# A recurrent layer with routed experts on eight cores: the gate projections interleaved with the other work in another order

**Trace summary.** The page is one execution under the profiler, slowest core; times in us unless marked ns, Lnnn a source line. Parts: engine busy times, 40 slices in busy tenths (PEclk is TensorE's granted clock), DMA queues, the critical chain, the costliest instruction groups (busy, mean ns, idle before and its releaser), DMA issues.

```text
span 1672.6 us, 28253 instructions; the slowest of 8 cores (1648.6 to 1672.6 us)
## 1 busy us (share of the span) xinstructions
PE 1430.6 (86%) x8148; PEld 757.8 (45%) x8148; DVE 545.9 (33%) x897; ACT 635.0 (38%) x1021; POOL 428.8 (26%) x384
## 2 busy tenths in 40 slices
PE   1388877868785799999999999999989999999960
PEld 1234333424333456666666666665434444444420
DVE  2366564666662200000000000000045455555556
ACT  5345485423333444444444444443022222222222
POOL 1010110122322411010110101001146566666663
PEclk9998787789896899999999999999999999999985
DMA  9814204081213686865949497493965466546332
GB/s 210 194 35 117 64 38 143 34 116 37 70 57 95 110 117 126 137 107 108 131 96 154 87 192 107 97 166 101 231 234 174 154 214 214 179 149 214 114 113 76
DMA packets 109000, 213.72 MB, mean 128 GB/s; under 512 B 6200, under 2 KB 71872, under 8 KB 106816
## 3 DMA queue, kind: packets, MB, share of 16 engines
q0 software_dynamic: 59872, 109.60, 34.7%
q1 hardware_dynamic: 48992, 102.31, 19.4%
HBM read 193.02 MB, written 67.11 MB: 156 GB/s over the span
## 4 chain that ended last, share of the span: by engine, by line
PE 53%; DVE 12%; POOL 10%; issue 7%; ACT 5%; DMA 5%; DVEq 5%; another core or an unknown queue 1%; ACTq 1%; POOLq 0%; SPq 0%
PE bank L654 35%; PE bank L571 9%; DMA xu<-x,idx_u 4%; PE bank L668 3%; POOL xnb L434 3%; DVE zv L1155 2%; POOL out L439 2%; ACT junk L725 2%; POOL xnu L425 2%; POOL yu L426 1%; DVE s_sb L873 1%; POOL xu L427 1%; DVE uts L1130 1%; DVE yv L1126 1%
## 5 line engine op out<-in xcount | busy, mean ns | idle before, releaser
L654 PE MATMUL bank<-xT,w 128*128 128x384 bf16 x3584 | 590.3, 328 | 1.2 <-issue 0.4
L654 PEld LDWEIGHTS bank<-xT,w 128*128 x3584 | 352.1, 98 | 235.5 <-issue 7.3
L706 ACT ACTIVATE st<-bank,b1sel 128x384 f32 x448 | 260.9, 582 | 333.5 <-PE bank L654 329.4
L1126 DVE TENSOR_TENSOR yv<-bank,xnb 128x512 f32<-128x512 f32 x64 | 41.2, 686 | 799.9 <-PE bank L668 631.9
L668 PE MATMUL bank<-wo_sb,itB 128*128 128x512 bf16 x1024 | 228.4, 382 | 5.7 <-DMA wo_sb<-wo 5.7
L668 PE MATMUL bank<-wo_sb,itA 128*128 128x512 bf16 x1024 | 225.7, 379 | 2.3 <-issue 1.9
L371 POOL TENSOR_SCALAR f_sb<-f_sb 128x512 f32<-128x512 f32 x64 | 54.0, 843 | 419.5 <-ACT f_sb L759 419.3
L668 PEld LDWEIGHTS bank<-wo_sb,itB 128*128 128x128 bf16 x1024 | 100.6, 98 | 128.7 <-issue 9.5
L668 PEld LDWEIGHTS bank<-wo_sb,itA 128*128 128x128 bf16 x1024 | 100.1, 98 | 123.4 <-issue 3.1
L387 POOL DMA_DIRECT2D w<-w x64 | 47.6, 778 | 404.3 <-PE bank L654 385.7
L808 ACT ACT_TABLE_LOAD x32 | 41.1, 1283 | 262.7 <-DVEq L1136 262.7
(11 more groups left out here) (161 smaller groups left out, 1138.6 us busy)
## 6 DMA issues: line engine op xcount, KB each, us to landing
w<-w POOLq DMA_DIRECT2D x64, 512.0 KB, 24.5
inter<-st SPq DMA_DIRECT2D x32, 1024.0 KB, 14.5
itA<-inter SPq DMA_DIRECT2D x8, 2048.0 KB, 10.3
itB<-inter SPq DMA_DIRECT2D x7, 2048.0 KB
x_a<-x SPq DMA_DIRECT2D x4, 2048.0 KB, 13.7
x_b<-x SPq DMA_DIRECT2D x4, 2048.0 KB, 16.4
xnr<-xn SPq DMA_DIRECT2D x8, 1024.0 KB, 7.8
ysr<-ytm SPq DMA_DIRECT2D x8, 1024.0 KB
```

What stands on the lines that cost most here:

```text
L654: ins = te.matmul(bank[W1BANKS[n % NWB]][:, 0:SW], w1k[s % 2][k][:, bass.ds(v, 128)], xT[:, (j * KC + k) * SW:(j * KC + k + 1) * SW], star ...
L706: ins = sc.activation(st[c % NR][:, bass.ds(v, SW)], bank[W1BANKS[n % NWB]][:, 0:SW], AF.Gelu, bias=b1sel[:, j * IC + c:j * IC + c + 1])
L1126: v.tensor_tensor(yv[b][:, half * TT:(half + 1) * TT], bank[2 * (n % 4) + half][:, :], xnb[b][:, half * TT:(half + 1) * TT], OP.add)
```

**Starting point.**

| what | before |
|---|---|
| time, median of 3 runs (lowest to highest) | 1672.48 us (1671.24 to 1674.07) |
| the profiled execution's own time; its span | 1674.19 us; 1672.6 us on the slowest core (1648.6 to 1672.6) |
| TensorE matmuls busy | 1430.6 us (86%) |
| VectorE / ScalarE / GpSimd busy | 545.9 / 635.0 / 428.8 us |
| mean granted TensorE clock, all cores | 0.935 to 0.940 of full speed |

**Computes.**

```python
xn = layernorm(x)                        # (16, 2048, 1024) f32
# recurrent part, on xn
r = rmsnorm(xn) * norm_w
f = maximum(sigmoid(r @ w_forget.T), 0.9); i = 1 - f
v = r @ w_input.T                        # only its sum over each head of 128 is needed
o = sigmoid(r @ w_output.T)
h = f_t * h + i_t * v_t                  # step by step in time; 8 heads of 128 x 128
s = xn + o_t * h.sum(axis=-1)
# routed part, on xn
e = argmax(xn @ W_router)                # one of 4 experts for each token
y = gelu(xn @ W1[e] + b1[e]) @ Wo + bo + xn
g = silu(layer_norm(y) * gamma + beta)
return x + s * g
```

**Patch.**

- The loads of `wf` and `wow` are split in halves, each with a semaphore of its own, and `wow` is loaded ahead of `wi`; the second tile of `x` is loaded once `wi` has landed.
- The weight transposes go through the three projection banks, and their evictions are shared by VectorE and ScalarE. The forget projections of the first four chunks follow the transposes of `wf`, then come the transposes of `wow`, the output-gate projections of these chunks, and then the head sums (`do_W`, `do_V`).
- Instead of blocks, a table gives the side work of each of the 64 chunks: transposes of tiles, statistics, normalised tiles by halves, nine parts of the sort; the results of a tile are transposed one group at a time. The evictions of head sums and of the logits move from VectorE to ScalarE.
- The one-hot tiles of the sort are made from bf16 operands. Ten gathers are issued in the last chunks of the first stage. The gathers are interleaved with the first three chunks of the second stage (`FC`), and the last tile's result transposes too; `w1`'s second slice is loaded by rows as gather buffers come free.
- In the third stage GpSimd's loop is written anew: before, it was unit n, scatter n-1, gather n+2; now units 0 and 1 come first, then scatter n, gather n+3, unit n+2.

The core of the diff:

```diff
-W1BANKS = [0, 1, 2, 3, 4, 7]
+W1BANKS = [0, 1, 2, 7, 3, 4]
...
+EARLY = 4
+SUMS_FROM = {2: 5, 3: 11, 4: 16, 5: 23, 6: 28, 7: 35}
+PE_AT = {q: [] for q in range(NT * KC)}
+SUMS_AT = {3: [(1, 0), (1, 1)], 4: [(1, 2), (1, 3)]}
+STAT_AT, ROOT_AT, XR_AT, XN_AT = {2: 1}, {5: 1}, {3: [(1, 0)], 4: [(1, 1)]}, {6: (1, 0), 7: (1, 1)}
+PE_AT[6] += [("T", 1, 0), ("T", 1, 1), ("T", 1, 2)]
+PE_AT[7] += [("T", 1, 3), ("T", 1, 4), ("T", 1, 5), ("T", 1, 6), ("T", 1, 7)]
+PE_AT[9].append(("R", 1))
+for _t, _q in SUMS_FROM.items():
+    for _i in range(4):
+        SUMS_AT.setdefault(_q + _i, []).append((_t, _i))
+        PE_AT[_q + 7 + _i] += [("T", _t, 2 * _i), ("T", _t, 2 * _i + 1)]
+    STAT_AT[_q + 3], ROOT_AT[_q + 4] = _t, _t
+    XR_AT[_q + 5], XR_AT[_q + 6] = [(_t, 0)], [(_t, 1)]
+    XN_AT[_q + 7], XN_AT[_q + 8] = (_t, 0), (_t, 1)
+    PE_AT[_q + 12].append(("R", _t))
+for _t in range(1, NT):
+    PE_AT[8 * _t - 1].append(("V", _t))
+PE_AT[50].append(("S", 1))
+PE_AT[57].append(("S", 2))
+PE_AT[62].append(("S", 3))
+SORT_AT = {48: 1, 51: 2, 52: 3, 53: 4, 54: 5, 55: 6, 58: 7, 59: 8, 63: 9}
...
         def g_of(s, ch, j):
+
+            if s == 0 and ch < FC:
+                return FC * j + ch
             return (s * CH + ch) * NSLOT + j
 
...
+                store_xn(0)
+                sy.wait_ge(d_wi, 16)
+                for i in range(13, 16):
+                    n = PJ["O", i]
+                    sy.wait_ge(pj_R[n % 3], nth(n, 3))
                 load_x(1)
-                for t in range(NT):
...
-                g.dma_start(out=wf_nat[:, :].rearrange("p (j k) -> p j k", j=KC),
-                            in_=wf[:, :].rearrange("(j p) k -> p j k", p=128)).then_inc(d_wf, 16)
+                for h in range(2):
+                    g.dma_start(out=wf_nat[:, h * 4 * D:(h + 1) * 4 * D].rearrange("p (j k) -> p j k", j=4),
+                                in_=wf[h * TT:(h + 1) * TT, :].rearrange("(j p) k -> p j k", p=128)).then_inc(d_wf[h], 16)
+                for h in range(2):
+                    g.dma_start(out=wow_nat[:, h * 4 * D:(h + 1) * 4 * D].rearrange("p (j k) -> p j k", j=4),
+                                in_=wow[h * TT:(h + 1) * TT, :].rearrange("(j p) k -> p j k", p=128)).then_inc(d_wo[h], 16)
                 g.dma_start(out=wi_nat[:, :].rearrange("p (j k) -> p j k", j=KC),
                             in_=wiw[:, :].rearrange("(j p) k -> p j k", p=128)).then_inc(d_wi, 16)
-                g.dma_start(out=wow_nat[:, :].rearrange("p (j k) -> p j k", j=KC),
-                            in_=wow[:, :].rearrange("(j p) k -> p j k", p=128)).then_inc(d_wo, 16)
...
-                    if n == 4 * KC + 4:
-                        last = TR["T7"] + 7
+                    if n == 47:
+                        last = TR["T", NT - 1, KC - 1]
                         g.wait_ge(tr_R[last % 2], nth(last, 2))
                         g.wait_ge(d_xn, 16 * NT)
                         load_w1(0)
-                    if n >= 5 * KC + KC and n < 5 * KC + KC + XG:
-                        gather(n - 6 * KC)
-                for b in range(XG, NBK):
+                    if n >= 59:
+                        gather(2 * (n - 59))
+                        gather(2 * (n - 59) + 1)
+                for b in range(10, NBK):
                     gather(b)
-                for s in range(1, SL):
-                    if s == 1:
-                        last = NTR - 1
-                        g.wait_ge(tr_R[last % 2], nth(last, 2))
-                    else:
-                        last = g_of(s - 2, CH - 1, NSLOT - 1)
-                        g.wait_ge(w_R[last % NWB], nth(last, NWB))
+                load_rows(1, 6)
+                load_rows(1, 7)
+                for k in (3, 4, 5, 0, 1, 2):
+                    b = NBK - XG + (2 * k + XG - (NBK - XG) % XG) % XG + 1
+                    last = TR["G", b, 1]
+                    g.wait_ge(tr_R[last % 2], nth(last, 2))
+                    load_rows(1, k)
+                for s in range(2, SL):
+                    last = g_of(s - 2, CH - 1, NSLOT - 1)
...
+                def do_T(t, k):
+                    n = TR["T", t, k]
                     te.wait_ge(v_xr, t + 1)
-                    for k in range(KC):
-                        n = TR["T%d" % t] + k
-                        fill_tr(n)
-                        for sub in range(SUB):
-                            ins = te.transpose(tr[n % 2][:, sub * 128:(sub + 1) * 128],
...
+                def proj(q, which, wT):
+                    t, c = q // KC, q % KC
+                    n = PJ[which, q]
+                    fill_pj(n)
+                    for k in range(KC):
+                        ins = te.matmul(pj[n % 3][:, :], wT[:, k * D + c * 128:k * D + (c + 1) * 128],
+                                        xrT[t % 4][:, k * TT:(k + 1) * TT], start=(k == 0), stop=(k == KC - 1))
+                    ins.then_inc(pj_R[n % 3], 1)
+
+                def heads(q):
+                    t, c = q // KC, q % KC
+                    if c == 0:
+                        te.wait_ge(vl_F, VL["V", t] + 1)
+                    if q >= 2:
+                        te.wait_ge(vb_F[q % 2], q // 2)
+                    te.matmul(vb[q % 2][:, :], sel_bf[:, c * 128:(c + 1) * 128], vs_bf[t % 2][:, :],
+                              start=True, stop=True).then_inc(vb_R[q % 2], 1)
+
+                def others(q):
+                    t, c = q // KC, q % KC
+                    if t > 0:
+                        do_Y(t - 1, c)
+                    for what in PE_AT[q]:
+                        if what[0] == "T":
+                            do_T(what[1], what[2])
+                        elif what[0] == "R":
+                            do_R(what[1])
+                        elif what[0] == "V":
+                            do_V(what[1])
+                        else:
+                            do_S(what[1])
 
                 te.wait_ge(v_cst, 1)
...
+                for k in range(KC):
+                    do_T(0, k)
+                do_R(0)
+                do_C()
+                do_wT("F", wf_nat, d_wf)
+                for i in range(13, 16):
+                    te.wait_ge(pj_F[PJ["F", i] % 3], nth(PJ["F", i], 3))
+                for q in range(EARLY):
+                    proj(q, "f", wfT)
+                do_wT("O", wow_nat, d_wo)
+                for i in range(13, 16):
+                    te.wait_ge(pj_F[PJ["O", i] % 3], nth(PJ["O", i], 3))
+                for q in range(EARLY):
+                    proj(q, "o", woT)
+                do_W()
+                do_V(0)
+                for q in range(EARLY - 1):
+                    heads(q)
                 er = []
+                for q in range(EARLY, NT * KC):
+                    proj(q, "f", wfT)
+                    proj(q, "o", woT)
+                    if q == EARLY:
+                        heads(EARLY - 1)
+                    heads(q)
+                    others(q)
...
+                for h in range(SB):
+                    do_G(0, h)
+                te.wait_ge(d_w1[0], 128)
...
+                    emptied_tr(TR["G", SB * j + SB - 1, 1])
+                    for i in range(max(FC, SB)):
+                        if i < FC:
+                            first(0, i, j)
+                        if i < SB and j + 1 < NSLOT:
+                            do_G(j + 1, i)
+                    if j == 0:
+                        for i in range(KC):
+                            do_Y(NT - 1, i)
+                for c in range(FC, IC):
+                    if c % CH == 0:
+                        te.wait_ge(d_w1[c // CH % 2], 128 * (c // CH // 2 + 1))
+                    for j in range(NSLOT):
+                        first(c // CH, c % CH, j)
 
...
+                def ev_R(t):
+                    sc.wait_ge(vl_R, VL["R", t] + 1)
+                    sc.copy(lg_all[:, t * SUB * E:(t + 1) * SUB * E], vl[:, 0:SUB * E]).then_inc(vl_F, 1)
+
+                def ev_V(t):
+                    sc.wait_ge(vl_R, VL["V", t] + 1)
+                    sc.copy(vs_bf[t % 2][:, :], vl[:, :]).then_inc(vl_F, 1)
...
+                for part in range(4):
+                    sums(0, part)
+                root(0)
+                for k in range(KC):
+                    ev_T(0, k)
+                ev_R(0)
+                sc.wait_ge(v_cm, 1)
+                ev_wT("F", wfT)
+                for q in range(EARLY):
+                    gate(q, "f", f_sb)
+                ev_wT("O", woT)
+                for q in range(EARLY):
+                    gate(q, "o", o_sb)
+                ev_V(0)
+                for q in range(NT * KC):
+                    if q >= EARLY:
+                        gate(q, "f", f_sb)
+                        gate(q, "o", o_sb)
+                    others(q)
...
+                    if n in STAT_AT:
+                        stat(STAT_AT[n])
+                    for tile_half in XR_AT.get(n, []):
+                        make_xr(*tile_half)
+                    if n in XN_AT:
```

(196 more changed lines are left out.)

518 lines of the change are left out of this document (177 added, 341 removed).

**Outcome.** The changed kernel takes 1585.03 us (median of 1576.05, 1578.94, 1591.11 and 1733.05) against 1673.28 us before. The profiled execution took 1576.05 us, with a span of 1574.2 us on its slowest core.

The account below looks back on a forecast made before the run. TensorE was taken to set the pace, though mostly waiting in the first stage and at the seam to the second. 1672 us less 73 (first stage) and 20 (second), third unchanged, gave about 1579; predicted 1580 us, between 1535 and 1640.

Parts of the forecast that it names:

- the 20 us that it was to win: Second stage, 661 us before: three chunks of products filling the gathers were to win about 20 us.
- the sum: Whole kernel: 1672 us before, less 73 in the first stage and 20 in the second, about 1579 us.
- head sums cannot go before about 70 us: Start of the first stage: the same 12 MB of weights still have to come, which keeps head sums until about 70 us.
- the eight projections done by then: Start of the first stage: 8 of the 128 projections are done before the head sums can go.
- the forecast 76: First stage: chunk 4 was put at 76 us.
- 12 us of waiting for the second tile: First stage: TensorE was to wait 12 us for the second tile, which is loaded later.
- 60 chunks at 5.7 us: First stage, chunks 4 to 63: projections, head sum, transposes, logits, sort and waits at 5.7 us each, 342 us.
- 0.65 are waits: First stage, each of chunks 4 to 63: 0.65 us of waits for evictions, an estimate.
- 430 us in all: First stage: projections were to end near 430 us instead of 503, 73 us won.
- the 1.6 us for head sum, transposes, logits and sort: First stage, each chunk: about 0.2 us for the head sum and 1.4 for transposes, logits and sort.
- The way in which it could have become slower: First stage: hand-overs lower TensorE's clock, a chunk takes 8.5 us, the kernel about 1750 us; slower given 0.08.
- three chunks to fill the gathers: Second stage: three chunks of products fill TensorE's time during the gathers, about 20 us won.

Follow-up runs that it names:

- another run of the same first stage on the same chip: The changed kernel with a fourth store buffer, used by chunk 3 of the second stage alone; 1585.2 us, 0.9395 of before.

**Why the prediction was right, and where its terms were off.**

**The outcome and its cause.** The forecast was 1580 us (1535 to 1640); 1585 us was measured (1576 to 1591), 0.945 of before. That the two lie so close is partly luck: the first stage ended 29 us earlier than forecast, and the second won none of the 20 us that it was to win. All of the gain lies in the first stage, whose last projection ends at 401.1 us instead of 502.8; the second and third stage take as long as before, within 2 us on the slowest cores.

The main cause is that the side work is dealt to the chunks instead of lying in heaps. With the heaps put back into the changed kernel, that stage ended at 453.6 us on its quickest core, 52 us later than in the changed kernel: 27 us of it as idle time of TensorE and 26 us as longer busy time, at a mean granted clock of 0.91 instead of 0.97. Against another run of the same first stage on the same chip, where the core was granted 0.81 for part of it, it is still 44 us. The engines work through their queues in order, so a heap on one holds up all hand-overs behind it: before, TensorE waited 33.3 us in four places for VectorE to copy head sums, and 29.4 us of this in three places where parts of the sort stood ahead of the copy. The Trainium skill's page "PSUM — Partial Sum Buffer" (Engine vs sequencer instructions) says the same of the queues of ScalarE, VectorE and GpSimd, that they are strict first in, first out; the waits of this case agree.

**The second cause was not in the sum.** The prediction said that 12 MB of weights have to come first, so that head sums cannot go before about 70 us, and it gave the early start to the eight projections done by then. The bytes were right and the traffic beside them was left out: before, the loads of the second to fourth tile and the stored rows ran at the same time, and the last weights landed at 80.1 us. With these held back they land at 55; with them let loose again (in a kernel without early projections) at 69.6, and the stage ends 13 to 20 us later. The Trainium skill's page "DMA: Bandwidth & Descriptors" (Issuing engines are not separate DMA queues) states that transfers of all issuing engines run on the same 16 DMA engines and interleave; the landing times of this case agree. Chunk 4 then came at 71.7 us, near the forecast 76, but not for the reason given: the weights were there at 55 us, and the early projections stood ahead of the head sums.

**The early projections are worth little.** The prediction counted 8 of 128 projections as done early. Taking them out moved 14 us of work behind the first head sums, but these then began at 55 us instead of 67, and the stage ended 2 to 6 us later; the time stayed at 1580 us. In the changed kernel the weights of the head sums land while TensorE still works on them.

**The pace of a chunk: the mechanism right, the work a little too large.** The forecast was 76 us for chunk 4, 12 us of waiting for the second tile and 60 chunks at 5.7 us, of which 0.65 are waits: 430 us in all. Measured: chunk 4 at 71.7 us, and from there to 401.1 us TensorE was busy for 281.8 us and idle for 47.6. The sum had 303 us busy and 51 idle, so its waits were sized well, and of the 29 us that it was off, 21 lie in the work: 4.7 us a chunk instead of 5.05. As the projections alone take 3.45 us, the 1.6 us for head sum, transposes, logits and sort were at most 1.25.

The gain itself was more than fewer waits. From the second tile's head sums on, 56 chunks took 298.2 us (5.3 each); before, the same stretch took 357.1 us (6.4 each). So 59 us were won there, and the other 43 by those head sums coming at 102.9 us instead of 145.6. The 2,148 matmuls of the stage were busy for 359.3 us at a mean granted 0.88 before and for 317.8 us at 0.97 after, so 41.5 of the 101.7 us came as shorter matmuls and 60.2 as idle time less. The sum has the clock in it without naming it: 3.45 us are 16 projections in before's quickest chunks, while others took up to 5.98 us there. The way in which it could have become slower, TensorE's run broken by hand-overs so that its clock falls, went the other way: most waits were 1 to 3 us, and the clock rose; with the heaps put back it fell again.

**The second stage: 20 us expected, none won.** The step that failed is "three chunks to fill the gathers", taken without a look at what follows and at the pace of the phase itself. The filling worked: with one chunk instead of three, the stage took 7 to 19 us longer, with the gather phase at a clock of 0.72 instead of 0.95. Two things took the gain away.

First, three chunks now end together at 509 to 512 us, their three stores start at once, beside the load of the second weight slice, and TensorE stands for 21.7 us (9.5 to 21.6 on the other cores). A buffer of its own for the fourth chunk took that wait away. On two cores it put one of 7.1 and 13.4 us for the weight slice in its place, so there the transfers in that stretch, and not the ring of buffers alone, are the limit; DMA was at 0.91 from 508 to 540 us. On the other six cores a lower clock hid what it would have been worth.

Second, the gather phase became 13 to 14 us longer, with three chunks (105.7 us) and with one (106.5 us), than before with one (92.3 us). Its first transposes come 5.6 us after the last projection instead of 15.7, but then run for 98.6 us instead of 76.2. A likely part is the new order within a slot: before, TensorE transposed the next slot while ScalarE emptied the last transposes of this one; after, it goes to this slot's products at once and waits for ScalarE, 16.3 us in 12 places. This is read from the traces; no run put the old order back.

**The third stage** was read rightly: the rewritten loop gives the same order, and it took 509.7 us after 508.5.

**What stays open.** The parts measured one at a time (heaps 44 to 52, loads 13 to 20, evictions moved off VectorE 8 to 11, early projections 2 to 6 us) come to 67 to 89 of 101.7 us; parts that lean on each other need not add up, and the split weight evictions and the smaller parts of the sort were not tried alone. Why the gather phase became longer was not tried either.

**What to carry to other kernels.**

Where engines hand small pieces to one another in order, deal periodic side work out over the steps rather than in heaps: here that took away the long waits and, with them, the lower clock of the engine that sets the pace. At the start, hold back every transfer that is not needed yet; what a load takes depends on what runs beside it. When work of several steps is merged to fill a gap, look at what they release together at its end: buffers, stores and the next weights come due at the same moment. And when the order inside a step changes, look at which wait the old order had covered.

**What the hardware showed that was not expected.**

The one-hot tile of the sort was changed from f32 to bf16 operands and took the same time, 4.424 us after and 4.426 us before, for 128 x 4096 elements. One operand of it is a row repeated and the other a value repeated along the row. The Trainium skill's page "VectorE: DVE Perf Modes" (What auto-detection actually checks) wants every tensor 16-bit and with a step of 1 or -1 for the faster mode of a two-source operation; a value repeated has a step of 0, and by that rule, the trace agrees. No run here had all steps at 1, so that the step is the reason is not shown.

The gather phase, up to the 13th slot, took 106.5 us (401.4 to 507.9) with one chunk of products between the gathers and 105.7 us (401.1 to 506.8) with three: 208 more matmuls cost nothing. TensorE was busy for 70.5 us in the first case and for 79.0 in the second; its granted clock was 0.72 in the one and 0.95 in the other.
